# A graph network kernel: the layer norm statistics of its fifth pass taken for two groups at once, with four buffers for gathered rows

## The chip, the cores and the metric

The kernel runs on one core of a Trainium2 chip. The metric is the time of the program on the device in microseconds (us); lower is better. Three runs of the kernel before gave 5583.06, 5583.62 and 5588.4 us, median 5583.62.

Engines: PE is TensorE (matmuls; PEld its weight loads), DVE VectorE, ACT ScalarE, POOL GpSimd, SP SyncE. Each takes its instructions in the order in which they were written for it; between engines only semaphores order the work. "L2545" is line 2545 of the kernel before.

## The reference

Four graph layers over 50000 nodes of 256 features and 25000 edges, sorted by destination. Each is preceded by a layer norm and a relu. The fifth and sixth passes of the kernel compute the last layer:

```
h = jnp.maximum(_layernorm(x, axis=-1), 0.0)
...
def _gcn_layer(x, W, b, src, dst, norm, n_nodes):
    xt = x @ W
    msg = xt[src] * norm[:, None]
    agg = jax.ops.segment_sum(msg, dst, num_segments=n_nodes)
    return jax.nn.relu(agg + b)
...
h6 = _gcn_layer(h5_all, W6, b6, src, dst, norm, N_NODES)
h7 = _gcn_layer(h6, W7, b7, src, dst, norm, N_NODES)
out = h7 @ Wp + bp
```

The layer norm of a row x is (x - mean) / sqrt(var + 1e-5). Since the sum over edges is linear, the fifth pass sums normalised source rows first and multiplies by W6 afterwards.

## The kernel before

The program is a row of passes, one after the other, with a barrier between them. The fifth (class TurnedPass, table X3, from 4599.9 us on) walks over the edges in 49 groups (NG) of four tiles (G) of 128 edges. For each group n:

- POOL gathers the 512 source rows into got, one indirect DMA for each tile (L2500).
- DVE takes bn_stats of each tile (L2617), then 13 small operations on one number for each row and tile (lines 223 to 231 in layernorm_stats, 149 to 165 in rsqrt, L2607): they give rt (the scale) and nm (the shift). They form a chain in which nearly each waits for the one ahead. The chain is a Python generator of eleven pieces; take() puts a given number of pieces behind each other instruction of DVE.
- ACT writes h = relu(got * rt + nm), four instructions (L2666).
- DVE writes sel and mask (L2518, L2520, "select"): which edge of a tile goes to which sum, and where a sum goes on from the edge before.
- PE multiplies h by sel into acc (L2532): sums within a tile.
- DVE carries sums on from tile to tile: eight instructions agg (L2545, "carry_on"), two for each tile.
- PE multiplies agg by W6 and adds the bias into m6 (L2646, L2648, L2649; rows print it as m); ACT applies relu into put (L2673); SP stores put to T7 (L2592).

The passes are software pipelines. In step k, POOL gathers group k when its buffer is free; DVE does bn_stats of group k, then the aggs of group k-3 with the small operations of group k between them, then select of group k-1; PE does acc of k-2 and m6 of k-4, tile by tile in turn; ACT does h of k and then put of k-4.

What an instruction waits for stands in the hold calls. Those that matter here: got, h, sel, acc, agg, put and the statistics have two buffers each. POOL's gather of group n waits for h of n-2. ACT's h of n waits for the statistics of n and for acc of n-2. The first agg of group b waits for acc of b and for m6 of b-2, which read the buffer that it writes. PE's acc of b waits for sel and mask of b and for h of b; m6 of c waits for agg of c and, for its bank, for put of c-1.

The sixth pass is the same class on table T7, with a scatter of the results by POOL at its end.

Of the kernel before, what the change touches and what calls it, by code (L numbers as in the profile page):

```python
# [24 lines left out]
ACT = mybir.ActivationFunctionType  # L25
AX = mybir.AxisListType

P = 128
D = 256
KB = D // P  # L30
UNROLL = 2
G = 4
# [16 lines left out]
def hold(eng, sem, value, passed):  # L49

    base = 0
    if type(sem) is Running:
        sem, base = sem.sem, sem.base
    if type(value) is int:
        if value > 0:
            eng.wait_ge(sem, base + value)  # L56
    else:
        eng.wait_ge(sem, value + base)
        eng.sem_inc(passed, 1)
# [74 lines left out]
def take(steps, count=None):  # L134


    while count is None or count > 0:
        if next(steps, "end") == "end":
            return
        if count is not None:  # L140
            count -= 1
# [94 lines left out]
def gnn_program(nc, x, src, dst, edge_weight, W1, a_src1, a_dst1, b1, W2, a_src2, a_dst2, b2,  # L236
# [9 lines left out]
    NG = T // G  # L246
# [14 lines left out]
    X3 = dram("X3", (N + EP, D))  # L261
    T7 = dram("T7", (P + EP, D))
# [10 lines left out]
    with ctx:  # L273
# [45 lines left out]
        gathered_in = [running("gathered_a", SLOTS), running("gathered_b", SLOTS)]  # L319
# [295 lines left out]
        with Phase() as ph:  # L615
# [14 lines left out]
            st = ph.sb("st", [P, 2 * G, 6])  # L630
            mean, dm = ph.sb("mean", [P, 2 * G]), ph.sb("dm", [P, 2 * G])
            var, ra = ph.sb("var", [P, 3 * G]), ph.sb("ra", [P, 3 * G])
            rt, nm = ph.sb("rt", [P, 2, 3 * G]), ph.sb("nm", [P, 2, 2 * G])
# [490 lines left out]
        class EdgePass(Phase):  # L1124
# [3 lines left out]
            def __init__(self, width, gathers, table, scatters=False):  # L1128
                self.width, self.gathers, self.out, self.scatters = width, gathers, table, scatters
# [454 lines left out]
        with SoftPass(HQ, 2, D + HQ, (F1, 0), (F1, 1), F2) as ph:  # L1584
# [3 lines left out]
            d = ph.done  # L1588
# [15 lines left out]
            pair = ph.sb("pair", [TB, 2, 2])  # L1604
# [248 lines left out]
        with SoftPass(HQ, 2, D + HQ, (F2, 7), (F2.rearrange("n (q w) -> (n q) w", w=8), 6), H2) as ph:  # L1853
            ph.step("x1", "stats", "tp", "gt", "qm", "q")
            d = ph.done
# [3 lines left out]
            st, mean, dm = ph.sb("st", [P, GS, 6]), ph.sb("mean", [P, GS]), ph.sb("dm", [P, GS])  # L1859
            var, ra = ph.sb("var", [P, GS]), ph.sb("ra", [P, GS])  # L1860
            rt, nm = ph.sb("rt", [P, 2, GS]), ph.sb("nm", [P, 2, GS])
# [139 lines left out]
        with EdgePass(D + NH, [(H2, 7), (Q2, 8)], HL) as ph:  # L2001
            ph.step("tp", "ht", "kvm", "kv", "score", "exp", "x2", "stats", "h", "tp3", "h3", "mm", "raw",
                    "hr", "sq", "xl")
            d = ph.done
# [8 lines left out]
            h = ph.sb("h", [P, 2, G, D])  # L2013
# [227 lines left out]
        with SoftPass(1, 1, 259, (HL, 7), None, X3) as ph:  # L2241
            ph.step("scaled", "hc", "sq", "unc", "tanh", "tiles_turned", "tile_sums", "sums_turned", "tile_carry", "carry_turned",
                    "filled", "filled_turned")
            d = ph.done
# [218 lines left out]
        class TurnedPass(Phase):  # L2463

            def __init__(self, table, col, out, scatters=False):
                self.table, self.col, self.out, self.scatters = table, col, out, scatters

            def __enter__(self):  # L2470
                Phase.__enter__(self)
                self.drow = self.sb("drow", [P, 2, G * P])
                self.sel = self.sb("sel", [P, 2, G, P])
                self.mask = self.sb("mask", [P, 2, G, P])
                self.agg = self.sb("agg", [P, 2, KB, G * P])
                self.got = self.sb("got", [P, 2, G, D])
                self.put = self.sb("put", [P, 2, G, D])
                self.acc = [self.ps(f"acc{k}", [P, G, KB, P]) for k in range(2)]
                self.got_in = gathered_in[0]
                self.put_out = scattered_out if self.scatters else self.slots("put_out", 2)  # L2480
                self.ctl_in = self.slots("ctl_in", 2)
                self.done = {k: self.sem(k) for k in ("start", "sel", "acc", "agg", "put")}
                return self
# [11 lines left out]
            def gather(self, pool, at, bound, free, count):  # L2495

                hold(pool, free, count, self.passed["pool"])
                for t in range(G):
                    tile = at.n * G + t
                    nc.gpsimd.indirect_dma_start(  # L2500
                        out=self.got[:, at.slot, t, :], out_offset=None, in_=self.table,
                        in_offset=bass.IndirectOffsetOnAxis(ap=index[:, tile, self.col:self.col + 1], axis=0),
                        bounds_check=bound, oob_is_err=False).then_inc(self.got_in[at.slot].sem, 16)

            def gathered(self, eng, at, passed):
                hold(eng, self.got_in[at.slot], 16 * G * (at.use + 1), passed)

            def select(self, dve, at):

# [44 lines left out]
                hold(eng, self.put_out[at.slot], each * at.use, passed)  # L2554

            def __exit__(self, *err):
                for pair in (self.got_in, self.put_out) if self.scatters else (self.got_in,):
                    for k in range(2):
                        pair[k].base += 16 * G * ((NG + 1 - k) // 2)
                return Phase.__exit__(self, *err)  # L2560

        with TurnedPass(X3, 7, T7) as ph:
            ph.step("stats", "h", "m6", "ch")
            d = ph.done
            h = ph.sb("h", [P, 2, G, D])
            st, mean, dm = ph.sb("st", [P, G, 6]), ph.sb("mean", [P, G]), ph.sb("dm", [P, G])
            var, ra = ph.sb("var", [P, G]), ph.sb("ra", [P, G])  # L2570
            rt, nm = ph.sb("rt", [P, 2, G]), ph.sb("nm", [P, 2, G])
            m6 = [ph.ps(f"m6{k}", [P, 2, D]) for k in range(2)]

            with nc.Block() as block:
                @block.gpsimd
                def _(pool):
                    nc.gpsimd.memset(ph.agg[:, :, :, :], 0.0).then_inc(d["start"], 1)
                    bound = pool.to_reg(ph.table.shape[0] - 1)

                    def group(at):  # L2580
                        ph.gather(pool, at, bound, d["h"], at.n - 1)
                    unrolled(pool, NG, 0, group)

                @block.sync
# [12 lines left out]
                @block.vector  # L2597
                def _(dve):
                    link = Chain(dve, d["ch"])
                    pv = ph.passed["dve"]  # L2600
                    V = nc.vector
                    dve.wait_ge(d["start"], 1)

                    def shifts(sl):
                        yield from layernorm_stats(nc, link, st, mean[:, :], dm[:, :], var[:, :])
                        yield from rsqrt(nc, link, rt[:, sl, :], var[:, :], ra[:, :], ROOT)
                        V.scalar_tensor_tensor(nm[:, sl, :], mean[:, :], -0.5, rt[:, sl, :],  # L2607
                                               ALU.mult, ALU.mult).then_inc(d["stats"], 1)

                    def group(at):  # L2610
                        s, b = at.back(1), at.back(3)
                        steps = iter(())
                        if at.alive(NG):
                            ph.gathered(dve, at, pv)
                            hold(dve, d["h"], at.n - 1, pv)
                            for t in range(G):
                                last = V.bn_stats(st[:, t, :], ph.got[:, at.slot, t, :])  # L2617
                            link(last)
                            steps = shifts(at.slot)
                        if b.alive(NG):  # L2620
                            hold(dve, d["m6"], b.n * 2 - 2, pv)
                            for t in range(G):
                                ph.carry_on(dve, b, t, steps, 2)
                        take(steps)
                        if s.alive(NG):
                            ph.select(dve, s)
                    pipeline(dve, NG, 3, group)
# [27 lines left out]
                @block.scalar  # L2655
                def _(act):
                    pa = ph.passed["act"]

                    def group(at):
                        c = at.back(4)  # L2660
                        if at.alive(NG):
                            sl = at.slot
                            hold(act, d["stats"], at.n + 1, pa)
                            hold(act, d["acc"], at.n * G - G, pa)
                            for r in range(G):
                                last = nc.scalar.activation(h[:, sl, r, :], ph.got[:, sl, r, :], ACT.Relu,  # L2666
                                                            bias=nm[:, sl, r:r + 1], scale=rt[:, sl, r:r + 1])
                            last.then_inc(d["h"], 1)
                        if c.alive(NG):
                            ph.free_put(act, c, pa)  # L2670
                            for o in range(2):
                                hold(act, d["m6"], c.n * 2 + (o + 1), pa)
                                nc.scalar.activation(ph.put[:, c.slot, 2 * o:2 * o + 2, :], m6[o][:, :, :],  # L2673
                                                     ACT.Relu).then_inc(d["put"], 1)
                    pipeline(act, NG, 4, group)
# [146 lines left out]
```

## Time and profile before

| | |
|---|---|
| median of three runs | 5583.62 us |
| the profiled execution, and its span | 5589.25 us, 5587.5 us |
| mean granted TensorE clock | 0.909 of full speed |
| busy, whole span: PE, DVE, ACT, POOL | 4533.2, 4275.5, 2954.0, 3464.2 us |
| fifth pass: first gather, first gather of the sixth | 4599.92, 4997.16 us |

The times of rows count from the start of the span. "Busy" is what an engine executes; what it waits for is no part of it. A clock of 1.00 is 2.4 GHz, 0.50 is 1.2 GHz. The ends of matmuls are modelled. A bracket at a row's end is the idle time of that engine ahead of the row and what ended it; an instruction that waits for several semaphores is put down to one of them.

### The profile page before, as it was taken

How to read it: one execution, taken by the hardware profiler on the slowest of the kernel's cores; microseconds unless marked ns; L12 is line 12 of the kernel's file. 1: busy time of each engine (PE TensorE's matmuls, PEld its weight loads, DVE VectorE, ACT ScalarE, POOL GpSimd, SP SyncE). 2: the span in 40 equal slices, each digit the busy share in tenths (PEclk: the TensorE clock that was granted, in tenths of full speed). 3: DMA queues.
4: the chain of work that ended last, by engine and by line, in shares of the span. 5: the costliest groups of instructions: out<-in, count | busy, mean ns of one | idle time of the engine just before them, and what ended most of it. 6: DMA issues, size and time to landing. Idle time of an engine off the chain costs nothing. (4 is left out here: it accounts for less than half of the span.)

```text
span 5587.5 us, 76194 instructions
## 1 busy us (share of the span) xinstructions
PE 4533.2 (81%) x21160; PEld 3368.9 (60%) x21160; DVE 4275.5 (77%) x12711; ACT 2954.0 (53%) x7524; POOL 3464.2 (62%) x3009
## 2 busy tenths in 40 slices
PE   4999999999588888467876788888857647878887
PEld 3888888888456666346655455555534436655555
DVE  5999999999688888288985477777758878865554
ACT  2999999999334444234444355655535533421111
POOL 3766666665377764488882777777344425547776
PEclk9999999999799999678888899999978879999998
DMA  4888888888534443277775355555447765544443
GB/s 140 303 311 311 310 311 307 309 312 304 176 116 131 125 126 106 73 235 246 247 257 179 113 153 149 151 158 150 135 145 253 255 211 161 173 150 136 147 150 126
DMA packets 651611, 1096.76 MB, mean 196 GB/s; under 512 B 88390, under 2 KB 471814, under 8 KB 651069
## 3 DMA queue, kind: packets, MB, share of 16 engines
q1 hardware_dynamic: 525754, 837.10, 43.8%
q0 software_dynamic: 125440, 254.79, 16.0%
q8 instruction: 177, 2.90, 0.2%
q14 instruction: 240, 1.97, 0.1%
HBM read 523.88 MB, written 575.95 MB: 197 GB/s over the span
## 5 line engine op out<-in xcount | busy, mean ns | idle before, releaser
L832 PE MATMUL mm<-w,tt 128*128 128x264 f32 x3136 | 732.4, 387 | 2.6 <-ACT tt L876 2.6
L832 PEld LDWEIGHTS mm<-w,tt 128*128 128x128 f32 x3136 | 582.6, 191 | 92.6 <-ACT tt L876 2.8
L1379 POOL DMA_INDIRECT aim<-F,index x392 | 551.2, 1406 | 119.5 <-issue 119.2
L1379 POOL DMA_INDIRECT got<-F,index x392 | 494.0, 1260 | 208.1 <-issue 109.1
L1538 ACT ACTIVATE rows<-acc 128x260 f32<-128x260 f32 (+1 forms) x588 | 227.1, 386 | 623.5 <-PE acc L1529 623.5
L798 POOL DMA_INDIRECT place<-PLACE,place_ix x392 | 412.0, 1051 | 119.5 <-issue 119.5
L1525 PE MATMUL acc<-got,sel 128*128 128x260 f32 (+1 forms) x1176 | 424.6, 448 | 74.6 <-DVE sel L1500 68.8
L2545 DVE SCALAR_TENSOR_TENSOR agg<-mask,agg,acc 128x128 f32<-128x128 f32 x784 | 248.4, 344 | 256.8 <-PE acc L2532 143.4
L770 POOL DMA_INDIRECT xd<-in_x_dram,index x196 | 230.9, 1178 | 314.4 <-DMA XD<-xd 282.3
L832 PE MATMUL mm<-wl,tt 128*128 128x264 f32 x1568 | 413.1, 387 | 0.6 <-ACT tt L876 0.6
L1269 PE MATMUL kv<-wkv,ht 128*128 128x512 f32 x784 | 387.7, 619 | 0.1
L1379 POOL DMA_INDIRECT got<-HL,index x196 | 225.0, 1148 | 209.6 <-PE acc L1529 157.0
L1529 PE MATMUL acc<-rows,carry 128*128 128x260 f32 (+1 forms) x1008 | 344.9, 426 | 8.3 <-ACT rows L1538 1.9
L1438 PE MATMUL turned<-ident,top 128*4 128x128 f32 (+1 forms) x588 | 123.7, 377 | 278.0 <-DVE top L1430 151.5
L2795 ACT ACTIVATE yt<-m,b_col 128x512 f32<-128x512 f32 x98 | 67.5, 689 | 507.9 <-PE m L2771 507.9
L1525 PEld LDWEIGHTS acc<-got,sel 128*128 128x128 f32 x1176 | 251.5, 226 | 138.4 <-DVE sel L1500 82.3
L876 ACT ACTIVATE tt<-tp 128x512 f32<-128x512 f32 x588 | 314.8, 589 | 11.7 <-PE tp L822 10.9
L1187 POOL DMA_INDIRECT got<-H,index x196 | 230.9, 1178 | 131.6 <-PE tp L1264 83.1
L832 PEld LDWEIGHTS mm<-wl,tt 128*128 128x128 f32 x1568 | 261.6, 191 | 70.9 <-ACT tt L876 1.3
L2500 POOL DMA_INDIRECT got<-X,index x196 | 195.8, 999 | 165.2 <-ACT h L2666 119.1
L2700 POOL DMA_INDIRECT out_dram<-put,index x196 | 227.0, 1158 | 66.6 <-issue 58.9
L2040 POOL DMA_INDIRECT deg_src<-DEG,index x196 | 229.5, 1171 | 59.7 <-issue 59.7
(362 smaller groups left out, 13420.7 us busy)
## 6 DMA issues: line engine op xcount, KB each, us to landing
F<-f1o SPq DMA_DIRECT2D x97, 528.0 KB
F<-f2o SPq DMA_DIRECT2D x97, 528.0 KB, 3.4
HL<-ho SPq DMA_DIRECT2D x97, 528.0 KB, 6.4
xin<-in_x_dram SPq DMA_DIRECT2D x97, 512.0 KB, 5.6
H<-h SPq DMA_DIRECT2D x97, 512.0 KB
X<-x3o SPq DMA_DIRECT2D x97, 512.0 KB, 3.4
out_dram<-oo SPq DMA_DIRECT2D x97, 512.0 KB
drow<-DSTF SPq DMA_DIRECT2D x84, 448.0 KB
```

The lines of the kernel that those rows point to most:

```text
L770: nc.gpsimd.indirect_dma_start(out=xd[:, n % 2, t, :], out_offset=None, in_=x, in_offset=bass.IndirectOffsetOnAxis(ap=index[:, tile, 1:2], ...
L798: nc.gpsimd.indirect_dma_start(out=place[:, t, k:k + 1], out_offset=None, in_=cells, in_offset=bass.IndirectOffsetOnAxis(ap=place_ix[:, t, ...
L832: last = nc.tensor.matmul(mm[PAIR[stage, q]][:, r, 0:F2W], lhs[:, q, 2 * r + k, :], w[:, k, :], start=(k == 0), stop=(k == KB - 1))
L876: nc.scalar.activation(tt[k][:, q, :, :], tp[q][:, :, :], ACT.Copy).then_inc(s["t_h"], 1)
L1187: nc.gpsimd.indirect_dma_start(out=self.got[k][:, at.slot, t, :], out_offset=None, in_=table, in_offset=bass.IndirectOffsetOnAxis(ap=index ...
L1269: last = nc.tensor.matmul(acc, lhs[:, k, :], w[:, k, :], start=(k == 0), stop=(k == KB - 1))
L1379: nc.gpsimd.indirect_dma_start(out=buf[:, n % SLOTS, t, :], out_offset=None, in_=table, in_offset=bass.IndirectOffsetOnAxis(ap=index[:, n ...
L1525: nc.tensor.matmul(acc, self.sel[:, s, t, :], self.got[:, n % SLOTS, t, 0:w], start=True, stop=False)
L1529: nc.tensor.matmul(acc, self.carry[:, s, t * P:(t + 1) * P], self.rows[:, s, t - 1, :] if t else self.crow[:, :], start=False, stop=True)\
L1538: nc.scalar.activation(self.rows[:, n % 2, t, :], self.acc[tile % 2][:, 0:self.width], ACT.Copy)\
L2040: nc.gpsimd.indirect_dma_start(out=deg_src[:, t:t + 1], out_offset=None, in_=DEG, in_offset=bass.IndirectOffsetOnAxis(ap=index[:, t, 3:4], ...
L2545: last = nc.vector.scalar_tensor_tensor(self.agg[:, sl, k, t * P:(t + 1) * P], self.mask[:, sl, t, :], before, self.acc[sl][:, t, k, :], A ...
```

## The change

In the fifth pass got has four buffers (held=4), with the semaphores for them; a gather waits for h of four groups back. On every even step DVE takes bn_stats of two groups, n and n+1, and the chain of small operations runs once for both, on 8 columns instead of 4. One piece of it follows each agg (each=1 where it was 2), so eight pieces follow the aggs of the even step and the last three those of the odd step after it. The generator is kept in steps[0] from one step to the next; what is left of it is put at the end of an odd step, or of the last step. ACT's h of group n waits for the statistics of the pair. rt and nm have two buffers of a pair each. st is filled with ones once, since group 48 has no partner. DVE waits for its own earlier statistics and for h of earlier groups ahead of each bn_stats. The sixth pass is written with the same class and keeps two buffers.

```diff
-            def __init__(self, table, col, out, scatters=False):
+            def __init__(self, table, col, out, scatters=False, held=2):
...
-                        out=self.got[:, at.slot, t, :], out_offset=None, in_=self.table,
+                        out=self.got[:, at.n % self.held, t, :], out_offset=None, in_=self.table,
...
-        with TurnedPass(X3, 7, T7) as ph:
+        with TurnedPass(X3, 7, T7, held=4) as ph:
...
-                        ph.gather(pool, at, bound, d["h"], at.n - 1)
+                        ph.gather(pool, at, bound, d["h"], at.n - 3)
...
+                    link(V.memset(st[:, :, :], 1.0))
+                    steps = [iter(())]
+
                     def group(at):
                         s, b = at.back(1), at.back(3)
-                        steps = iter(())
-                        if at.alive(NG):
-                            ph.gathered(dve, at, pv)
-                            hold(dve, d["h"], at.n - 1, pv)
-                            for t in range(G):
-                                last = V.bn_stats(st[:, t, :], ph.got[:, at.slot, t, :])
+                        pair = at.n // 2
+                        if at.alive(NG) and at.n % 2 == 0:
+                            hold(dve, d["h"], at.n - 2, pv)
+                            hold(dve, d["stats"], pair, pv)
+                            for k in range(2):
+                                if at.back(-k).alive(NG):
+                                    ph.gathered(dve, at.back(-k), pv)
+                                    for t in range(G):
+                                        last = V.bn_stats(st[:, k * G + t, :], ph.got[:, (at.n + k) % ph.held, t, :])
                             link(last)
-                            steps = shifts(at.slot)
+                            steps[0] = shifts(pair % 2)
                         if b.alive(NG):
                             hold(dve, d["m6"], b.n * 2 - 2, pv)
                             for t in range(G):
-                                ph.carry_on(dve, b, t, steps, 2)
-                        take(steps)
+                                ph.carry_on(dve, b, t, steps[0], 1)
+                        if at.n % 2 or not at.back(-1).alive(NG):
+                            take(steps[0])
                         if s.alive(NG):
                             ph.select(dve, s)
...
-                            hold(act, d["stats"], at.n + 1, pa)
+                            pair, col = at.n // 2 % 2, at.n % 2 * G
+                            hold(act, d["stats"], at.n // 2 + 1, pa)
                             hold(act, d["acc"], at.n * G - G, pa)
```

DVE's order in the kernel before, in the middle of the fifth pass: the end of one step's aggs, its select, and the start of the next step.

```order
L2545 SCALAR_TENSOR_TENSOR agg<-mask,agg,acc_7 128x128
L162 SCALAR_TENSOR_TENSOR ra<-ra,var 128x4
L165 SCALAR_TENSOR_TENSOR rt<-ra,rt 128x4
L2545 SCALAR_TENSOR_TENSOR agg<-mask,agg,acc_7 128x128
L2607 SCALAR_TENSOR_TENSOR nm<-mean,rt 128x4
L2545 SCALAR_TENSOR_TENSOR agg<-mask,agg,acc_7 128x128 x2
L2518 TENSOR_SCALAR sel<-drow,dst_col,norm 128x128 x4
L2520 TENSOR_TENSOR mask<-drow,dst_before 128x512
L2617 BN_STATS st<-got 128x6 x4
```

The chain of a group ends with nm ahead of the last two aggs of the step in which it began.

DVE's order in the changed kernel, the same part of the pass: the end of an even step, and the odd step after it.

```order
L2545 SCALAR_TENSOR_TENSOR agg<-mask,agg,acc_7 128x128
L162 SCALAR_TENSOR_TENSOR ra<-ra,var 128x8
L2518 TENSOR_SCALAR sel<-drow,dst_col,norm 128x128 x4
L2520 TENSOR_TENSOR mask<-drow,dst_before 128x512
L2545 SCALAR_TENSOR_TENSOR agg<-mask,agg,acc_7 128x128
L162 SCALAR_TENSOR_TENSOR ra<-ra,var 128x8
L2545 SCALAR_TENSOR_TENSOR agg<-mask,agg,acc_7 128x128
L165 SCALAR_TENSOR_TENSOR rt<-ra,rt 128x8
L2545 SCALAR_TENSOR_TENSOR agg<-mask,agg,acc_7 128x128
L2609 SCALAR_TENSOR_TENSOR nm<-mean,rt 128x8
L2545 SCALAR_TENSOR_TENSOR agg<-mask,agg,acc_7 128x128 x5
```

The last three pieces, nm among them, have moved past a select and behind the first three aggs of the odd step; the odd step has no bn_stats, and the next even step has eight.

## Rows read from the trace of the kernel before

**Rows 1.** Stretches: length, busy by engine (count), granted clock, DMA share, GB/s
```profile
4700.00:4760.00 60.00, 48.97 (x288) 39.13 (x288) 54.16 (x241) 25.11 (x51) 31.91 (x32) 1.00 0.60 176
```

**Rows 2.** Waits, 4600 to 4990: who for whom, us in all, times, longest
```profile
ACT h L2666 <- PE acc L2532: 178.4, 40, 7.1
```

**Rows 3.** In order of time, one step: start, us, engine, operation, idle before
```profile
4801.15 1.00 POOL L2500 DMA_INDIRECT got<-X,index  x1 [0.31 <-issue]
...
4801.50 0.61 PE L2532 MATMUL acc<-sel,h 128*128 128x128 f32 x4
...
4802.20 2.08 ACT L2666 ACTIVATE h<-got,nm,rt 128x256 f32<-128x256 f32 x4 [4.27 <-PE acc L2532]
...
4803.99 0.68 PE L2532 MATMUL acc<-sel,h 128*128 128x128 f32 x4 [0.90 <-issue]
4804.19 1.05 ACT L2673 ACTIVATE put<-m 128x512 f32<-128x512 f32 x2
4804.54 1.41 DVE L2617 BATCH_NORM_STATS2 st<-got 128x6 f32<-128x256 f32 x4 [0.65 <-DMA got<-X,index]
...
4804.90 0.67 PE L2646 MATMUL m<-w,agg 128*128 128x256 f32 x2 [0.23 <-ACT put L2673]
...
4805.98 0.35 DVE L2545 SCALAR_TENSOR_TENSOR agg<-mask,agg,acc 128x128 f32<-128x128 f32 x1
...
4808.80 0.61 PE L2532 MATMUL acc<-sel,h 128*128 128x128 f32 x4
4808.83 0.34 DVE L2545 SCALAR_TENSOR_TENSOR agg<-mask,agg,acc 128x128 f32<-128x128 f32 x1
...
4809.09 0.16 DVE L2607 SCALAR_TENSOR_TENSOR nm<-mean,rt 128x4 f32<-128x4 f32 x1
4809.20 0.61 DVE L2545 SCALAR_TENSOR_TENSOR agg<-mask,agg,acc 128x128 f32<-128x128 f32 x2
...
4809.51 2.07 ACT L2666 ACTIVATE h<-got,nm,rt 128x256 f32<-128x256 f32 x4 [4.27 <-PE acc L2532]
...
4809.79 0.60 PE L2649 MATMUL m<-w,agg 128*128 128x256 f32 x2
```

**Rows 4.** In order of time, ACT: h of group 6 and of group 48
```profile
4654.88 2.07 ACT L2666 ACTIVATE h<-got,nm,rt 128x256 f32<-128x256 f32 x4 [4.27 <-PE acc L2532]
...
4968.11 2.07 ACT L2666 ACTIVATE h<-got,nm,rt 128x256 f32<-128x256 f32 x4 [4.27 <-PE acc L2532]
```

**Rows 5.** In order of time, the drain: a last m6, and the aggs behind it
```profile
4981.39 0.60 PE L2649 MATMUL m<-w,agg 128*128 128x256 f32 x2
...
4982.03 2.60 DVE L2545 SCALAR_TENSOR_TENSOR agg<-mask,agg,acc 128x128 f32<-128x128 f32 x8 [3.10 <-PE m L2649]
```

**Rows 6.** In order of time: nm, and an h that waits for it
```profile
4832.04 0.15 DVE L2607 SCALAR_TENSOR_TENSOR nm<-mean,rt 128x4 f32<-128x4 f32 x1
...
4832.23 2.07 ACT L2666 ACTIVATE h<-got,nm,rt 128x256 f32<-128x256 f32 x4 [5.07 <-DVE nm L2607]
```

**Rows 7.** PE after two stops, in order of time, and stretches as in rows 1
```profile
4633.59 1.20 PE L2532 MATMUL acc<-sel,h 128*128 128x128 f32 x4 [3.29 <-DVE mask L2520]
...
4834.71 1.01 PE L2532 MATMUL acc<-sel,h 128*128 128x128 f32 x4 [2.41 <-DVE mask L2520]
...
4835.52 1.06 PE L2646 MATMUL m<-w,agg 128*128 128x256 f32 x2
...
4840.72 0.61 PE L2532 MATMUL acc<-sel,h 128*128 128x128 f32 x4
...
4633.55:4636.90 3.35, 3.31 (x11) 2.79 (x12) 2.83 (x13) 0.00 (x0) 2.74 (x3) 0.50 0.56 138
...
4834.95:4838.25 3.30, 3.30 (x13) 2.75 (x13) 3.12 (x18) 0.31 (x1) 2.61 (x3) 0.50 0.60 180
```

**Rows 8.** In order of time, the fill: the pass's first gather, h of group 4
```profile
4599.92 1.00 POOL L2500 DMA_INDIRECT got<-X,index  x1 [0.15 <-issue]
...
4640.27 2.07 ACT L2666 ACTIVATE h<-got,nm,rt 128x256 f32<-128x256 f32 x4 [7.09 <-PE acc L2532]
```

More of the change, by code:

```diff
@@ L2463, in gnn_program @@
         class TurnedPass(Phase):
-            def __init__(self, table, col, out, scatters=False):
-                self.table, self.col, self.out, self.scatters = table, col, out, scatters
+            def __init__(self, table, col, out, scatters=False, held=2):
+                self.table, self.col, self.out, self.scatters, self.held = table, col, out, scatters, held
             def __enter__(self):
@@ L2475, in __enter__ @@
                 self.agg = self.sb("agg", [P, 2, KB, G * P])
-                self.got = self.sb("got", [P, 2, G, D])
+                self.got = self.sb("got", [P, self.held, G, D])
                 self.put = self.sb("put", [P, 2, G, D])
                 self.acc = [self.ps(f"acc{k}", [P, G, KB, P]) for k in range(2)]
-                self.got_in = gathered_in[0]
+                self.got_in = (gathered_in[0] + gathered_in[1])[0:self.held]
                 self.put_out = scattered_out if self.scatters else self.slots("put_out", 2)
@@ L2500, in gather @@
                     nc.gpsimd.indirect_dma_start(
-                        out=self.got[:, at.slot, t, :], out_offset=None, in_=self.table,
+                        out=self.got[:, at.n % self.held, t, :], out_offset=None, in_=self.table,
                         in_offset=bass.IndirectOffsetOnAxis(ap=index[:, tile, self.col:self.col + 1], axis=0),
-                        bounds_check=bound, oob_is_err=False).then_inc(self.got_in[at.slot].sem, 16)
+                        bounds_check=bound, oob_is_err=False).then_inc(self.got_in[at.n % self.held].sem, 16)
             def gathered(self, eng, at, passed):
-                hold(eng, self.got_in[at.slot], 16 * G * (at.use + 1), passed)
+                hold(eng, self.got_in[at.n % self.held], 16 * G * (at.n // self.held + 1), passed)
             def select(self, dve, at):
@@ L2556, in __exit__ @@
             def __exit__(self, *err):
-                for pair in (self.got_in, self.put_out) if self.scatters else (self.got_in,):
+                for k in range(self.held):
+                    self.got_in[k].base += 16 * G * ((NG + self.held - 1 - k) // self.held)
+                if self.scatters:
                     for k in range(2):
-                        pair[k].base += 16 * G * ((NG + 1 - k) // 2)
+                        self.put_out[k].base += 16 * G * ((NG + 1 - k) // 2)
                 return Phase.__exit__(self, *err)
-        with TurnedPass(X3, 7, T7) as ph:
+        with TurnedPass(X3, 7, T7, held=4) as ph:
             ph.step("stats", "h", "m6", "ch")
@@ L2568, in gnn_program @@
             h = ph.sb("h", [P, 2, G, D])
-            st, mean, dm = ph.sb("st", [P, G, 6]), ph.sb("mean", [P, G]), ph.sb("dm", [P, G])
-            var, ra = ph.sb("var", [P, G]), ph.sb("ra", [P, G])
-            rt, nm = ph.sb("rt", [P, 2, G]), ph.sb("nm", [P, 2, G])
+            st, mean, dm = ph.sb("st", [P, 2 * G, 6]), ph.sb("mean", [P, 2 * G]), ph.sb("dm", [P, 2 * G])
+            var, ra = ph.sb("var", [P, 2 * G]), ph.sb("ra", [P, 2 * G])
+            rt, nm = ph.sb("rt", [P, 2, 2 * G]), ph.sb("nm", [P, 2, 2 * G])
             m6 = [ph.ps(f"m6{k}", [P, 2, D]) for k in range(2)]
@@ L2662, in group @@
                             sl = at.slot
-                            hold(act, d["stats"], at.n + 1, pa)
+                            pair, col = at.n // 2 % 2, at.n % 2 * G
+                            hold(act, d["stats"], at.n // 2 + 1, pa)
                             hold(act, d["acc"], at.n * G - G, pa)
                             for r in range(G):
-                                last = nc.scalar.activation(h[:, sl, r, :], ph.got[:, sl, r, :], ACT.Relu,
-                                                            bias=nm[:, sl, r:r + 1], scale=rt[:, sl, r:r + 1])
+                                last = nc.scalar.activation(h[:, sl, r, :], ph.got[:, at.n % ph.held, r, :], ACT.Relu,
+                                                            bias=nm[:, pair, col + r:col + r + 1],
+                                                            scale=rt[:, pair, col + r:col + r + 1])
                             last.then_inc(d["h"], 1)
```

## The prediction

> **What bounds the kernel now.** I read four views, in this order. First the busy times of a stretch in the middle of the fifth pass, to see which engine is fullest: of 60 us VectorE (DVE) works 54.16, TensorE (PE) 48.97, ScalarE (ACT) 25.11, at the full clock [rows 1]. That suggests DVE. Then the waits: the longest by far is another one, ACT's h (the normalised rows) waiting for PE's acc, 178.4 us in 40 waits [rows 2]. Third, one step in order of time [rows 3], to see who hands what to whom. It is a closed loop:
>
> - PE ends the last acc of a step (4801.50 + 0.61 = 4802.11; call this T). h has two buffers, so ACT may overwrite one only now: it starts h at 4802.20, that is T + 0.09 (I use 0.10, which the next step shows: 4809.41 to 4809.51).
> - ACT then empties the m6 bank of four groups back (put, 4804.19); it stands behind h in ACT's order.
> - PE's first m6 product needs that bank and starts at 4804.90, 2.70 after h's start.
> - From there PE has only its own work to the step's last acc: 4808.80 + 0.61 = 4809.41, 4.51 later. That is the next T.
>
> 0.10 + 2.70 + 4.51 = 7.31 us a step. Fourth, I test that on the whole pass: h starts at 4654.88 for group 6 and at 4968.11 for group 48 [rows 4], 313.23 us for 42 steps, 7.46 each; 42 bare loops are 307.0, so 6.2 us are stalls. So the loop sets the pace, and DVE, although fuller, does not: before its bn_stats it even stands idle 0.65 us for the gathered rows [rows 3].
>
> **What the change does to that loop.** Nothing of it is removed: h still waits for acc of two groups back, put still follows h, m6 still waits for put. What moves is the moment at which h's scale and shift (rt, nm) are ready. Call the group n, its step n, and let n be even.
>
> *Before*, all 13 small operations of group n stand between the eight aggs of one step, and nm comes at 4809.09, with h at 4809.51: 0.42 before it is needed [rows 3]. *After*, the 13 serve two groups. Eight of the eleven pieces go behind the eight aggs of step n, the last three (an L162, L165, nm) behind the first three aggs of step n+1, as the two order pieces show. But the aggs of step n+1 write a buffer that PE's m6 of step n still reads, so the first of them waits for that step's last m6, and everything after it in DVE's order waits too, nm included. In the drain the trace shows this wait bare: the m6 product ends at 4981.39 + 0.60 = 4981.99, the agg starts at 4982.03, released by it [rows 5]. So for even n, counted from T:
>
> - the step's last m6 ends at 4809.79 + 0.60 = 4810.39 against T = 4809.41: 0.98 [rows 3]; the agg starts 0.04 later [rows 5];
> - agg to a small operation 0.26 (4808.83 to 4809.09), from it to the next agg 0.11 (4809.09 to 4809.20): two such pairs and a third agg's 0.26 give 1.00 to nm's start [rows 3];
> - nm's start to h's start, where h waited for nm: 4832.04 to 4832.23, 0.19 [rows 6].
>
> Together h of an even group starts at T + 2.21 instead of T + 0.10, and the loop of that step is 2.21 + 2.70 + 4.51 = 9.42. For the odd group the numbers are long ready, and its step stays 7.31. Two steps: 16.73 against 14.62.
>
> Can DVE start those aggs earlier, or is it later still? In step n+1 it is early: the even step's aggs start 1.02 after the T before, and need 2.60 us bare [rows 5] and some 0.9 for the operations between; with sel and mask they end well ahead of the next T, 7.31 later. The eight bn_stats (2 x 1.41) fall into the slack behind an odd step. So the wait for m6 decides, and no speed of DVE shortens it.
>
> **The other edits.** Half of the small operations go: a carry with 13 of them lasts 4805.98 to 4809.81, 3.83; bare it is 2.60 [rows 3, 5]; so 1.23 a step becomes 0.6. It is worth nothing, since DVE has spare time. Eight columns instead of four change such an operation by an amount that I take as 0 (bounds 0 to 0.05 us each, three of them in the loop: 21 x 0.15 = 3 us). Four buffers let gathers start two steps earlier; the 0.65 waits vanish, also worth nothing while h waits for acc, though some of the 6.2 us of stalls go with them, which the sum below takes in because it uses bare loops. The memset and the wait of DVE for its own stats cost once or nothing.
>
> **Fill and drain.** The first stats wait for eight gathers instead of four. The 24th gather starts at 4599.92 + 23 x 1.30 = 4629.8 and lands, as the one of 4801.15 did by 4804.54, at most 3.4 later [rows 3, 8]; then two groups' stats end, a carry with eight pieces (some 3.4), a select (some 1.8), and 1.2 to h: about 4641 for h of group 4, against 4640.27 before [rows 8]. I take 0, bounds -2 and +4. Groups 6 to 46 are 21 even ones; group 48 gets its numbers in its own step. The drain and the sixth pass keep their order: 0.
>
> **The clock.** In an even step PE now stands still from the end of its first acc to m6: 2.21 + 2.70 - 0.98 - 0.68 = about 3.3 us (0.90 and 0.23 before, [rows 3]). After the stop of 3.29 us in the fill the granted clock was 0.50, the 1.2 GHz level; after one of 2.41 as well [rows 7]. There the stretch from m6 to the last acc took 4835.52 to 4841.33, 5.81 instead of 4.51: 1.30 lost. If the whole stretch ran low, products going from 0.60 to 1.06 us, it would be 4.51 x 0.46 / 0.60 = 3.46. Bounds 0 and 3.46 a pair; I take 1.30, and the high end in one pair of five: 1.73.
>
> The Trainium skill ("TensorE: Matmul & The Clock Gate", HAM oscillation) describes a loop whose wait recurs each turn and whose matmuls start throttled each turn; the two rows agree with it. By that every pair pays, as I take; by a clock that holds, the sum is the first rival's.
>
> **Sum.** 16.73 + 1.73 = 18.46 a pair; 21 pairs 387.7; less 313.2: +74.5 us. The profiled execution took 5589.25 (span 5587.5), so 5663.7 there; the median of the runs is 5583.62, 5.6 lower, so 5658.
>
> **Rivals.**
> 1. The same wait, but the clock stays up: 21 x 16.73 = 351.3, +38.1, 5622. For it: the stop of 0.90 a step has no low clock now. Against: both stops over 2.4 us shown here had one.
> 2. The same wait with the clock low through most stretches: up to 21 x 20.19 = 424.0, +110.8, 5694. A long low spell must begin inside the stop.
> 3. The loop stays 7.31 in both steps and only the stalls go: 307.0, -6.2, 5577, within 0.2%. It needs nm of an even group by T + 0.1, against the order pieces: nm stands behind three aggs which wait for the last m6.
> 4. Faster: DVE's fullness sets the step. It works 54.16/60 x 7.31 = 6.6 us a step and would work 6.0; with the 0.7 it does not fill now 6.7, without it 6.0: 42 x (7.46 - 6.7) = 32 to 61 us gained, 5522 to 5552. It decides only if h were free of acc. Against it are the 178.4 us of rows 2. The Trainium skill's rule to improve the engine with the highest occupancy first ("Perfetto Trace Analysis", Identifying the Most-Contended Engine) would name DVE here and so this result; the same page, under Optimizing Scalar/DVE Operations, would rather break instructions up where an unsaturated engine causes bubbles elsewhere, which speaks against grouping. Rows 2 and 3 side with the second.
>
> **How the numbers follow.** The forecast 0.64, rival 1 0.14, rival 2 0.12, rival 3 0.05, rival 4 0.05. A measurement of this kernel can tell about 0.2% (11 us) from no change. Slower by more: 0.64 + 0.14 + 0.12 = 0.90; within it 0.05; faster 0.05. The range reaches from rival 1 less 5 us for the fill (5617) to most of rival 2 (5686) and leaves out about 0.15.
>
> **What would show it.** In the profile after: h's starts alternately about 7.3 and 9.4 to 11 us apart, 16.7 to 18.5 a pair; h of even groups released by DVE's nm, odd ones by PE's acc; the first agg of odd steps released by PE's m6; DVE's waits for gathers near 0; a clock of 0.50 once a pair, and a PE stop of some 3.3 us ahead of it. Wrong would be even spacing (rivals 3 and 4), or h of even groups released by acc.

## The result: slower by 1.5%, a little more than forecast

The changed kernel takes 5669.8 us (median of 7 runs, 5664.29 to 5671.94); the kernel before, run beside it, 5584.47 (8 runs). The ratio is 1.0151, 95% interval 1.0139 to 1.0162, or 85 us more. The forecast was 74.5 us more, 5658 us, with a range of 5617 to 5686.

In the profiled executions the loss lies in the fifth pass: from its first gather to the sixth pass's first gather, 397.24 us before and 482.55 after, 85.3 more. The two spans (5587.5 and 5666.9) differ by 79.4 us, so the rest of the program was 5.9 us shorter in the second. That rest also differs between the kernels below, from 5174.6 to 5190.2 us, although none of them changes it; so a pass is the finer measure of a change.

The waits of the changed kernel from 4600 to 5090 us (who waited for whom: us in all, times, longest):

```profile
ACT h L2676 <- DVE nm L2609: 186.5, 24, 34.3
...
DVE agg L2545 <- PE m L2658: 147.3, 45, 5.1
ACT h L2676 <- PE acc L2532: 143.8, 23, 7.0
PE m L2655 <- ACT put L2684: 104.2, 43, 3.5
...
DVE st L2625 <- DMA got<-X,index: 16.8, 4, 6.8
```

Against [rows 2]: h now waits about half of the time for nm, in 24 waits, one for nearly each even group (the 34.3 us are the first, in the fill), and in the others for acc. The aggs wait 45 times for m6. DVE's waits for gathers are gone but for four in the fill.

One pair of steps in order of time (start, us, engine, operation, idle before):

```profile
4857.09 2.08 ACT L2676 ACTIVATE h<-got,nm,rt 128x256 f32<-128x256 f32 x4 [5.78 <-PE acc L2532]
...
4859.79 0.67 PE L2655 MATMUL m<-w,agg 128*128 128x256 f32 x2 [1.37 <-ACT put L2684]
...
4864.68 0.60 PE L2658 MATMUL m<-w,agg 128*128 128x256 f32 x2
4865.11 0.61 PE L2532 MATMUL acc<-sel,h 128*128 128x128 f32 x4
4865.31 0.35 DVE L2545 SCALAR_TENSOR_TENSOR agg<-mask,agg,acc 128x128 f32<-128x128 f32 x1 [2.28 <-PE m L2658]
...
4866.30 0.16 DVE L2609 SCALAR_TENSOR_TENSOR nm<-mean,rt 128x8 f32<-128x8 f32 x1
4866.38 1.69 DVE L2545 SCALAR_TENSOR_TENSOR agg<-mask,agg,acc 128x128 f32<-128x128 f32 x5
4866.49 2.08 ACT L2676 ACTIVATE h<-got,nm,rt 128x256 f32<-128x256 f32 x4 [6.37 <-DVE nm L2609]
...
4868.48 1.05 ACT L2684 ACTIVATE put<-m 128x512 f32<-128x512 f32 x2
...
4869.19 1.19 PE L2655 MATMUL m<-w,agg 128*128 128x256 f32 x2 [3.47 <-ACT put L2684]
...
4875.70 0.61 PE L2532 MATMUL acc<-sel,h 128*128 128x128 f32 x4
...
4876.41 2.07 ACT L2676 ACTIVATE h<-got,nm,rt 128x256 f32<-128x256 f32 x4 [6.88 <-PE acc L2532]
...
4877.38 0.35 DVE L2545 SCALAR_TENSOR_TENSOR agg<-mask,agg,acc 128x128 f32<-128x128 f32 x1 [4.85 <-PE m L2658]
```

This is the chain of [rows 3] with one link more. The last m6 ends at 4865.28, the agg behind it starts 0.03 later, nm 0.99 after that, h 0.19 after nm, m6 2.70 after h. In the kernel before, h stood 0.10 behind acc. PE stops for 3.47 us ahead of m6 (1.37 in the step before), and its first two products there last 1.19 instead of 0.67.

The clock, in two stretches behind such stops and over 21 pairs (length, busy PE, PEld, DVE, ACT, POOL with counts, granted clock, DMA share, GB/s):

```profile
4869.20:4873.90 4.70, 4.70 (x14) 3.67 (x15) 3.34 (x10) 0.33 (x1) 3.73 (x4) 0.50 0.69 210
4850.80:4856.90 6.10, 5.93 (x28) 5.02 (x29) 3.51 (x11) 0.50 (x2) 3.90 (x4) 0.73 0.68 210
4658.00:5052.00 394.00, 292.31 (x1515) 241.25 (x1515) 247.96 (x986) 127.50 (x252) 158.08 (x157) 0.87 0.47 137
```

Behind the stop ending at 4869.19 the clock is at its lower level, 1.2 GHz, all through these 4.7 us; behind the one before, for about half of 6.1 us. The mean over the pairs is 0.87; the kernel before has 0.99 from 4655 to 4968. DVE is busy 63% of the time instead of 90%: less work in a longer pass.

### The profile page after: what moved, and what is told of

It reads as the page before. It is cut to its first block and busy times, and to the rows that moved or that the text cites. A ratio compares the mean times of both kernels' runs of the same rounds, so it can differ in the third digit from the quotient of the medians.

```text
span 5666.9 us, 75838 instructions
## 1 busy us (share of the span) xinstructions
PE 4566.5 (81%) x21160; PEld 3403.9 (60%) x21160; DVE 4235.4 (75%) x12400; ACT 2956.1 (52%) x7524; POOL 3456.4 (61%) x3009
## 5 line engine op out<-in xcount | busy, mean ns | idle before, releaser
L2676 ACT ACTIVATE h<-got,nm,rt 128x256 f32<-128x256 f32 x196 | 101.4, 588 | 330.4 <-DVE nm L2609 186.5
```

## The experiments

Times are ratios to the kernel before run beside each, with 95% intervals. "The pass" is the time from its first gather to the sixth pass's.

| run | what | ratio | pass, us |
|---|---|---|---|
| the change | | 1.0151 (1.0139 to 1.0162) | 482.55 |
| x1_rest_first | nm ahead of the odd step's aggs | 0.9996 (0.9986 to 1.0007) | 392.94 |
| x2_held4_only | before, four buffers alone | 0.9990 (0.9980 to 0.9999) | 387.09 |
| x3_pe_filler | the change, PE kept busy in the stop | 1.0078 (1.0058 to 1.0097) | 438.39 |
| x4_rest_first_put_halves | x1 and ACT's other order | 0.9904 (0.9884 to 0.9924) | 342.10 |
| x5_before_put_halves | before, ACT's other order alone | 1.0008 (0.9998 to 1.0017) | 398.05 |
| x6_after_put_halves | the change and ACT's other order | 0.9903 (0.9884 to 0.9922) | 339.24 |
| x7_x4_two_buffers | x4 with two buffers | 1.0329 (1.0310 to 1.0347) | 583.47 |
| x8_each2_put_halves | chain in the even step, ACT's other order | 0.9917 (0.9899 to 0.9935) | 350.50 |
| x9_held4_put_halves | before, four buffers and ACT's other order | 0.9960 (0.9946 to 0.9974) | 372.98 |

### Is it the place of nm?

x1 moves three operations ahead of the waiting agg and changes nothing else:

```diff
                             steps[0] = shifts(pair % 2)
+                        if at.n % 2:
+                            take(steps[0])
                         if b.alive(NG):
                             hold(dve, d["m6"], b.n * 2 - 2, pv)
```

> The changed kernel with one move: on odd steps the last three pieces of the chain (L162, L165, nm) stand ahead of the first agg instead of behind the first three. Same number of operations, same pairs, same four buffers. Theory (nm stands behind aggs that wait for PE's m6, and that alone makes the change slow): h of every group is released by acc again, each step 7.31 us, no PE stop of 3.5 us, clock 1.00; the pass loses the 85 us, total 5576 to 5584. Rival (eight bn_stats in a row, or the pairing as such, hold back DVE): h of even groups stays late, 5650 or more.

Measured: 5574.14 us beside 5579.4, ratio 0.9996. ACT in order of time:

```profile
4806.52 2.07 ACT L2678 ACTIVATE h<-got,nm,rt 128x256 f32<-128x256 f32 x4 [4.27 <-PE acc L2532]
...
4813.83 2.07 ACT L2678 ACTIVATE h<-got,nm,rt 128x256 f32<-128x256 f32 x4 [4.27 <-PE acc L2532]
```

7.31 us apart and released by acc, as in [rows 3]. The whole loss is gone while pairs, eight bn_stats in a row and four buffers stay, so none of those was it. The rival falls. Nothing is gained either: the loop of 7.31 is back.

### Do the gathers bound the pass before?

x2 gives the kernel before four buffers (held=4, gather waits for h of four groups back) and nothing else.

> The kernel before with four buffers for gathered rows and nothing else. Theory (the loop of acc, h, put and m6 sets 7.31 us a step whatever the gathers do): DVE's waits for gathers go, the steps stay 7.31, total 5576 to 5585, at most the 6.2 us of stalls gained. Rival (the gathers were part of what bounds the pass): step 7.0 or less, 5570 or lower. Rival (four gathers ahead burden the DMA queues): above 5600.

Measured: 0.9990, some 6 us, the size of the stalls (the pass is 10 us shorter, its fill included). Two steps, ACT in order of time:

```profile
4803.27 2.07 ACT L2668 ACTIVATE h<-got,nm,rt 128x256 f32<-128x256 f32 x4 [4.27 <-PE acc L2532]
...
4810.57 2.07 ACT L2668 ACTIVATE h<-got,nm,rt 128x256 f32<-128x256 f32 x4 [4.27 <-PE acc L2532]
```

7.30 us: the waits of DVE for rows that [rows 3] shows (0.65) vanish and the step does not move. Neither rival holds.

### What does the clock cost by itself?

x3 is the changed kernel with matmuls that nobody reads, placed in the stop:

```diff
                                 if t == 0:
                                     hold(pe, d["agg"], (c.n + 1) * G, pp)
+                                    if at.n % 2 and 6 < at.n < 48:
+                                        for _ in range(27):
+                                            nc.tensor.matmul(spare[:, 0:D], ones3[:, :], b6_parts[:, :], start=True, stop=True)
```

> The changed kernel with 27 short matmuls (those of the bias, 0.11 us each, 3.0 us together) into a spare bank that nobody reads, put where PE stops in odd steps ahead of m6. Theory (the clock adds about 2.06 us to a pair on top of the 2.1 us that h is late): the clock stays at 1.00, a pair takes 16.7 instead of 18.75, 21 x 2.06 = 43 us less than the changed kernel, 5627. Rival (the low clock lies beside the path, and the whole loss is the wait): 5665 to 5672. Rival (the added matmuls delay m6 themselves): above 5672.

Measured: 1.0078, which on the 5584.47 of the first comparison is 5628; the pass is 44.2 us shorter than the changed kernel's. ACT in order of time:

```profile
4813.22 2.08 ACT L2680 ACTIVATE h<-got,nm,rt 128x256 f32<-128x256 f32 x4 [6.37 <-DVE nm L2610]
...
4820.46 2.07 ACT L2680 ACTIVATE h<-got,nm,rt 128x256 f32<-128x256 f32 x4 [4.21 <-PE acc L2532]
...
4829.86 2.08 ACT L2680 ACTIVATE h<-got,nm,rt 128x256 f32<-128x256 f32 x4 [6.37 <-DVE nm L2610]
```

A stretch of it, columns as above:

```profile
4800.00:4860.00 60.00, 53.22 (x352) 44.91 (x352) 43.14 (x172) 21.25 (x42) 30.26 (x30) 1.00 0.56 165
```

With the clock at 1.00 the pair is 7.24 + 9.40 = 16.64 us (forecast 16.73), the late h and nothing else. So the 85 us split into some 41 for the late h and the fill and 44 for the clock that fell in the stop which the late h made. Work that is thrown away bought back half of the loss.

### What keeps the step at 7.31?

The loop runs through ACT's order: put stands behind h. x4, x5 and x6 place its first half, which frees the bank that PE needs first, ahead of h (put(c, o) is the old loop's body for half o):

```diff
                         c = at.back(4)
+                        if c.alive(NG):
+                            ph.free_put(act, c, pa)
+                            put(c, 0)
                         if at.alive(NG):
...
                         if c.alive(NG):
-                            ph.free_put(act, c, pa)
-                            for o in range(2):
...
+                            put(c, 1)
```

x4 does it on top of x1.

> x1 plus another order on ACT: the first half of put stands ahead of h, the second behind it. Theory (the step of 7.31 is a loop because put, which frees m6's bank, stands behind h, which waits for acc): the loop opens, DVE with some 12.7 us of work a pair sets the step at about 6.4, 42 x (7.46 - 6.4) = 45 us less than before, 5540. Rival (something else also keeps the step at 7.31, the h buffers or the carry): 5576 to 5584 as x1.

Measured: 0.9904, 53 us less than the kernel before, where 45 were expected. A stretch of it:

```profile
4700.00:4760.00 60.00, 56.32 (x350) 46.99 (x348) 57.72 (x228) 30.12 (x58) 41.37 (x39) 1.00 0.73 213
```

Two h of even groups in order of time:

```profile
4811.66 2.07 ACT L2686 ACTIVATE h<-got,nm,rt 128x256 f32<-128x256 f32 x4 [3.80 <-DVE nm L2609]
...
4824.15 2.08 ACT L2686 ACTIVATE h<-got,nm,rt 128x256 f32<-128x256 f32 x4 [3.42 <-DVE nm L2609]
```

12.49 us a pair, 6.25 a step, with DVE busy 57.72 of 60 us. From 4660 to 4900 DVE waits 0.4 us for another engine. Now DVE bounds the pass.

x6 does it to the changed kernel as it is, nm still late:

> The changed kernel as it is (nm of a pair behind three aggs of the odd step) with ACT's other order. Theory (the late nm costs only because m6 waits for put behind h): the late h of even groups no longer holds m6 of the first two tiles, only put's second half is late by some 0.6 us, steps of 6.4 to 6.6, 36 to 45 us less than before, 5534 to 5543. Rival (the late h itself delays PE's acc two steps on): 5576 or more.

Measured: 0.9903, 5529.42 us beside 5584.32, some 55 us less, where 36 to 45 were expected; as good as x4 and the shortest pass of all. Two h of even groups in order of time:

```profile
4818.17 2.08 ACT L2684 ACTIVATE h<-got,nm,rt 128x256 f32<-128x256 f32 x4 [3.63 <-DVE nm L2609]
...
4830.36 2.08 ACT L2684 ACTIVATE h<-got,nm,rt 128x256 f32<-128x256 f32 x4 [3.37 <-DVE nm L2609]
```

The pair is 12.19 us. h of even groups still waits for nm behind the aggs, and it costs nothing: m6 no longer stands behind that h. So the late nm did harm only through put. The pair is 0.30 us shorter than x4's, and DVE's order shows where: from the first agg or small operation of a step to its sel DVE takes 3.22 and 2.89 us in x6's two steps (4812.15 to 4815.37, 4817.00 to 4819.89), and 3.22 and 3.24 in x4's (4818.69 to 4821.91, 4811.07 to 4814.31), which runs three small operations without aggs between them. A longer fill takes part of that back: x6's pass is 2.9 us shorter than x4's, and the ratios don't tell the two apart.

x5 does it to the kernel before:

> The kernel before with ACT's other order alone: the first half of put ahead of h, the second behind it; two buffers, statistics of one group at a time. Theory (the loop of acc, h, put and m6 goes, and the next one is the gathers': h's end to the gather 0.27, 7.3 until bn_stats, 4.55 to nm, 0.2 and 2.07 to the end of h two groups on, 14.4 us for two steps; DVE's own work needs 7.0 a step): steps of about 7.2, some 11 us less than before, 5568. Rival (ACT's order alone was what bounded the pass): steps of 6.5 or less, 5540 or lower.

Measured: 1.0008, no gain where 11 us were expected: a miss. A row of the waits from 4650 to 4930 (us in all, times, longest):

```profile
DVE st L2617 <- DMA got<-X,index: 14.5, 13, 2.7
```

The same stretch, busy times and clock:

```profile
4650.00:4930.00 280.00, 228.48 (x1345) 186.45 (x1344) 251.96 (x1130) 117.16 (x223) 148.12 (x149) 0.97 0.56 176
```

The expectation took the loop of the gathers (7.2) and DVE's work (7.0) as two bounds of which the larger counts. But its h starts come 5.7 to 9.2 us apart, not evenly, 7.49 in the mean of 42 steps. DVE waits for rows in 13 steps, its only wait for others in this stretch: 14.5 of 280 us are 0.39 a step, and without them 7.10 would be left, near the 7.03 of x9, where they are gone. So the missing 11 us lie in these waits. Why the rows come late so often is not separated: by the gathers' loop alone, or also by the clock, which falls at times (0.97 here, 1.00 in x9).

### Four buffers and the pairing, once the loop is open

x9 has both parts that gained 0.1% or nothing alone, four buffers (x2) and ACT's order (x5), with the statistics of one group at a time.

> The kernel before with both four buffers (x2) and ACT's other order (x5), statistics still of one group at a time. Theory (two loops of about the same length stood in a row, acc-h-put-m6 of 7.31 and h-gather-bn_stats of 7.2 to 7.4; either alone gains nothing, both together leave DVE's own work, 1.41 + 3.83 + 1.7 = 6.95 a step): 42 x (7.46 - 6.95) = 21 us less than before, 5563; and the pairing is then worth the rest to x6 (steps of 6.23, 30 us). Rival (pairing is worth nothing, the two loops were all): steps of 6.25, 5530 as x6. Rival (a third loop): 5575 or more.

Measured: 0.9960, 22 us less. Two h in order of time:

```profile
4814.40 2.07 ACT L2676 ACTIVATE h<-got,nm,rt 128x256 f32<-128x256 f32 x4 [1.27 <-PE acc L2532]
...
4821.40 2.07 ACT L2676 ACTIVATE h<-got,nm,rt 128x256 f32<-128x256 f32 x4 [1.27 <-PE acc L2532]
```

Busy times and clock of a stretch:

```profile
4650.00:4930.00 280.00, 236.29 (x1435) 192.20 (x1434) 266.23 (x1195) 126.02 (x240) 150.34 (x151) 1.00 0.59 184
```

7.00 us a step (7.03 in the mean of 42), against 6.95 worked out from DVE's operations, DVE busy 95%. So two limits of nearly the same length had stood one behind the other, and opening either alone leaves the other: steps of 7.30 in x2, and of 7.49 with waits for rows in x5. From here pairing the statistics is worth the rest: x9 to x6 is 0.9960 to 0.9903, and 33.7 us of the pass.

The Trainium skill ("Perfetto Trace Analysis", Optimization Strategy) says that a bubble which recurs can mean too few buffers. The runs agree only in part: in x2 more buffers take away DVE's recurring wait for rows (0.65 us in [rows 3]), and the step stays at 7.30, since an order on ACT sets it; they matter in x9, once that order is changed.

x7 takes x4 back to two buffers:

> x4 with two buffers for gathered rows instead of four. Theory (statistics of a pair need both groups landed, and with two buffers the gather of the next odd group starts only at the end of h of this one: 7.8 us to its landing, 1.4 bn_stats, 5.5 to nm, 2 x 2.07 and 0.6 for both h and the put between: 19.6 us a pair): 9.8 a step, about 98 us more than before, 5677. Rival (gathers do not matter, as they did not in x2): 5527 as x4.

Measured: 1.0329, 184 us more where 98 were expected. The direction holds, the size does not. ACT in order of time:

```profile
4790.23 2.07 ACT L2686 ACTIVATE h<-got,nm,rt 128x256 f32<-128x256 f32 x4 [11.51 <-DVE nm L2609]
...
4796.25 2.07 ACT L2686 ACTIVATE h<-got,nm,rt 128x256 f32<-128x256 f32 x4 [1.27 <-PE acc L2532]
...
4812.30 2.08 ACT L2686 ACTIVATE h<-got,nm,rt 128x256 f32<-128x256 f32 x4 [11.62 <-DVE nm L2609]
```

The pair is 22.1 us, not 19.6. The expectation put 2.7 us between the two h of a pair; it is 6.02, because h of the odd group waits for a whole step of acc. In other pairs that distance is up to 7.65, and the mean pair is 22.5. The mean clock from 4700 to 5100 is 0.80; what that adds is not measured. Some 17 us more are the fill, which the expectation left out: 57.40 us from the first gather to h of group 4, against 40.35 in [rows 8]. So pairing needs the four buffers, though four buffers alone brought 0.1%.

### Where the chain is put, with the loop open

x8 is the changed kernel with two pieces behind each agg, so that the chain ends in the even step, and ACT's other order.

> The changed kernel with two pieces of the chain behind each agg, so that all eleven end in the even step, and ACT's other order. Theory (DVE's work sets the pace, 12.4 us a pair as in x4, whichever way nm is made early): 5520 to 5528, the same as x4 within the measurement. Rival (three pieces alone ahead of the odd step's aggs, 0.5 us a pair, are what x4 still loses): 21 x 0.5 = 10 us less than x4, 5517.

Measured: 0.9917, not told apart from x4 and x6 within the intervals, though its 5535.03 us lie above the expected 5520 to 5528; its pass is 8 to 11 us longer than theirs. The rival's 5517 is not reached. Two h of even groups in order of time:

```profile
4801.27 2.08 ACT L2684 ACTIVATE h<-got,nm,rt 128x256 f32<-128x256 f32 x4 [1.27 <-PE acc L2532]
...
4814.00 2.07 ACT L2684 ACTIVATE h<-got,nm,rt 128x256 f32<-128x256 f32 x4 [1.27 <-PE acc L2532]
```

12.73 us a pair, 0.54 more than x6. DVE's order again shows where: from the first agg of a step to its sel it takes 4.00 and 2.72 us (4810.52 to 4814.52, 4816.16 to 4818.88), 0.6 more than x6. Over 21 pairs 0.54 is 11 us, the whole distance to x6; of the 8 to x4 it is about 5, and 2 more lie in the fill. The number of operations is the same in all three. Of the three places for the chain, one piece behind each agg costs DVE least.

## Why the prediction came out, and which terms were off

- *The loop of 7.31 us* held: x1 and x2 return to it, and x4, x6 and x9 fall below it only when put's first half leaves its place behind h.
- *The late h* held to 0.02: from an odd h to the next even one 4857.09 to 4866.49 = 9.40 us, forecast 9.42; x3 gives the pair without the clock at 16.64 against 16.73. The widening to 8 columns cost nothing that shows.
- *The clock* was the term most in doubt and was sized too small. The step "1.30, and the high end in one pair of five: 1.73" failed in its share. From an even h to the next odd one takes 8.82 or 9.92 us in strict turn (ACT: 4885.81 to 4894.63, and 4866.49 to 4876.41), against 7.31 at full clock: 1.51 and 2.61, mean 2.06. The longer spell came behind every second stop, not one of five, though it never cost the 3.46 of the high end. The low end was also a little small: 1.30 came from a low spell that had begun ahead of the stretch, as the acc of 1.01 us in [rows 7] shows. 21 pairs at 0.33 are some 7 of the missing 11 us.
- *The fill* was put at 0 with bounds of -2 and +4; it was +4.7, just outside. These rows show it, POOL, PE and ACT in order of time:

```profile
4598.62 1.00 POOL L2500 DMA_INDIRECT got<-X,index  x1 [0.15 <-issue]
...
4640.00 1.19 PE L2532 MATMUL acc<-sel,h 128*128 128x128 f32 x4 [3.77 <-DVE mask L2520]
...
4640.99 2.07 ACT L2676 ACTIVATE h<-got,nm,rt 128x256 f32<-128x256 f32 x4 [8.80 <-DVE nm L2609]
...
4643.69 1.19 PE L2655 MATMUL m<-w,agg 128*128 128x256 f32 x2 [2.49 <-ACT put L2684]
...
4651.01 2.07 ACT L2676 ACTIVATE h<-got,nm,rt 128x256 f32<-128x256 f32 x4 [6.99 <-PE acc L2532]
```

  h of group 4 comes 42.37 us after the first gather, against 40.35 in [rows 8]: 2.0 late. From there to h of group 5 it is 10.02 instead of 7.31, another 2.7: the first h behind nm already makes a stop, and the low clock behind two stops in a row (1.19 for products of 0.67) was not in the estimate.
- *Drain and other passes*: from h of group 48 (5052.13) to the sixth pass's first gather (5081.17) 29.04 us; before it was 4968.11 to 4997.16, 29.05. As forecast, 0.
- *The sum*: 393.8 us for the 21 pairs (18.75 each, forecast 18.46) less 313.2, and 4.7 for the fill, are the 85.3 of the pass. The two misses, 6.1 in the pairs and 4.7 in the fill, point the same way; none hides another.
- *The rivals*: clock stays up (5622) is what x3 shows when the clock is held. The clock low through most stretches (5694) did not come: the longer spell cost 2.61 of 3.46, behind every second stop. The loop of 7.31 in all steps is x1. DVE's fullness as the bound was wrong for the kernel before, and became right only in x4, x6 and x9: going by the fullest engine, as the last rival does, named DVE two bounds too early. But it was near: x9 shows that DVE by itself needs 7.00 us a step, at 95% busy, so that its 90% before left 0.3 us a step and not 10%.

## What to carry to other kernels

Before work is taken off the fullest engine, add up the loop that a step closes through the others; if its sum is the step time to 0.01 us, less work gains nothing, and an operation moved behind a wait of that loop costs its delay every turn. In-order queues are where such loops hide: here one instruction of ACT, moved ahead of h's four, turned a loss of 1.5% into a gain of 1%. When two loops have nearly one length, try the cures together before dropping either: buffers gained 0.1% alone and order nothing, both 0.4% together, and pairing the statistics another 0.6% on top.

## What the runs showed of the hardware that was not expected

A stop of 3.47 us of TensorE, once a pair, was followed by the 1.2 GHz level in all 21 pairs, and this cost as much as the late h and the fill together: 44 us against 41. The cost alternated between 1.51 and 2.61 us with a steady period of two pairs, 37.5 us, so that the price read from one spell of the kernel before (1.30) was too low. In the same pass stops of 1.37 us, once a pair as well, had no low clock behind them (1.00 from 4859.80 to 4865.70).
